# Sums of a state scan by accumulating fp32 transposes, B spread by transposes, and new piece orders

**Profile.** One profiled execution on the slowest core, in us unless ns is written; L12 is line 12 of the kernel. 1 busy time (PEld: TensorE's weight loads), 2 busy tenths in 40 slices (PEclk: granted clock), 3 DMA queues, 4 the chain that ended last, 5 costly groups with the idle time before them and its releaser, 6 DMA issues.

```text
span 192.9 us, 3180 instructions; the slowest of 8 cores (187.5 to 192.9 us)
## 1 busy us (share of the span) xinstructions
PE 171.9 (89%) x1054; PEld 125.7 (65%) x1054; DVE 145.4 (75%) x272; ACT 123.3 (64%) x320; POOL 105.5 (55%) x78
## 2 busy tenths in 40 slices
...
GB/s 115 82 234 173 229 229 247 210 124 125 112 98 108 98 40 212 337 144 0 0 3 2 0 2 0 3 0 3 0 0 5 0 0 5 0 3 0 0 17 92
DMA packets 8671, 14.73 MB, mean 76 GB/s; under 512 B 784, under 2 KB 4560, under 8 KB 8656
## 3 DMA queue, kind: packets, MB, share of 16 engines
...
...
## 4 chain that ended last, share of the span: by engine, by line
PE 52%; DVE 12%; issue 11%; ACT 9%; DMA 7%; POOL 6%; SPq 1%; POOLq 0%; DVEq 0%; ACTq 0%
PE ps L1038 24%; DMA gate<-bc_rows 7%; PE ps L1139 6%; DVE hs L875 5%; PE ps L1186 5%; POOL hs L497 4%; PE ps L1062 3%; PE ps L1173 3%; PE ps L1175 2%; PE ps L1174 2%; PE ps L1211 2%; POOL th L497 2%; ACT ps L744 2%; PE ps L1015 2%; DVE hid L933 1%
## 5 line engine op out<-in xcount | busy, mean ns | idle before, releaser
L744 ACT ACTIVATE ps<-delta,A_neg 128x255 f32<-128x255 f32 x64 | 27.3, 465 | 11.6 <-DVE hs L875 10.4
L1062 PE MATMUL ps<-hs,ident 128*128 128x512 f32 x48 | 28.7, 734 | 5.1 <-POOL hs L497 2.6
L875 DVE TENSOR_TENSOR_SCAN hs<-ps,hs 128x512 f32<-128x512 f32 x24 | 28.7, 1211 | 1.5 <-POOL hs L488 1.0
L690 POOL TENSOR_TENSOR rstd<-var_eps,half_neg 128x2 f32<-128x2 f32 (+1 forms) x10 | 6.8, 684 | 37.4 <-DVE var_eps L898 37.2
L815 ACT ACTIVATE P<-ps,nb 128x128 f32<-128x128 f32 (+1 forms) x64 | 24.3, 403 | 1.5 <-DVE nb L978 0.8
L497 POOL TENSOR_TENSOR hs<-hs,cs 128x1024 f32<-128x1024 f32 x7 | 16.5, 2363 | 14.0 <-DVE hs L875 14.0
L926 DVE SCALAR_TENSOR_TENSOR th<-th,ps 128x256 f32<-128x256 f32 x32 | 13.2, 415 | 11.2 <-ACT gate L773 10.1
L1062 PEld LDWEIGHTS ps<-hs,ident 128*128 128x128 f32 x48 | 9.8, 223 | 16.7 <-issue 12.5
L540 POOL TENSOR_TENSOR Kx<-k_parts,head 128x1024 fp32r<-128x1024 f32 x7 | 13.3, 1895 | 9.6 <-DVE k_parts L950 7.4
L1081 PE MATMUL ps<-o_ch,ident 32*128 32x256 f32 x40 | 14.3, 488 | 2.5 <-DVE hs L488 2.5
L978 DVE TENSOR_REDUCE nb<-ps 128x2 f32<-128x384 f32 (+1 forms) x24 | 13.8, 595 | 2.6 <-PE ps L1175 2.4
...
## 6 DMA issues: line engine op xcount, KB each, us to landing
...
```

The source lines that it names most:

```text
L744: last = act.activation(dA[g % len(dA)][:, h, 1:], delta[j][:, h, 1:], ACT.Exp, scale=A_neg[:, h, i:i + 1])
L875: dve.tensor_tensor_scan(flat, dA[(j * NS + i) % len(dA)].rearrange("p h t -> p (h t)"), flat, 0.0, ALU.mult, ALU.add).then_inc(scn.sem, 1)
L1062: last = nc.tensor.matmul(bankY[:], ident[:], hs_slots[(j * NP + n) % STATES][:, m] .rearrange("p h t -> p (h t)"), start=n == 0 and m == ...
```

**Old kernel.**

| what | value |
|---|---|
| time, median of 3 runs | 194.94 us (194.14 to 195.8) |
| the profiled execution: its time, span of its slowest core | 194.65 us, 192.9 us |
| busy over the span: TensorE, VectorE, ScalarE, GpSimd | 171.9, 145.4, 123.3, 105.5 us |
| scans on VectorE (24 of the 32 in one group) | 28.7 us, 1211 ns each |
| VectorE's first dbu begins, its last scan ends | 13.63 us, 87.59 us |
| VectorE's waits for a spread by TensorE, ahead of the pieces at 43.28 and 49.59 us | 1.39, 0.61 us |
| VectorE's wait ahead of its product at 30.10 us | 1.41 us |
| a low part of stage A on VectorE (84.69 us) | 0.66 us |
| eviction of B and C rows, later of the summed channels, by ScalarE | 0.38, 0.46 us |

**Task.**

```python
x_dbl = jnp.einsum('bld,ed->ble', x, x_proj_w)          # 128 + 16 + 16 rows
B = x_dbl[..., DT_RANK:DT_RANK + D_STATE]               # 16 states
C = x_dbl[..., DT_RANK + D_STATE:]
delta = softplus(einsum('blr,dr->bld', delta_r, dt_proj_w) + dt_proj_b)
dA = exp(delta[..., None] * A);  dBu = (delta * u)[..., None] * B[:, :, None, :]
h = dA_t * h + dBu_t                                    # for each token
y_t = jnp.einsum('bdn,bn->bd', h, C_t)                  # the sum over states
x = _layernorm(x + y + u * D)
```

**Patch.** Sum: the eight transposes of a unit's two products (2 states, 2 channel halves, 2 token halves; matmuls with `is_transpose` against the identity) accumulate in one PSUM bank, which so holds tokens on partitions. The term u times (D + 1) is four matmuls with the diagonal into the same bank ahead of them. ScalarE's copy, the tile `r_ch` and the "turn_in" transposes go; the first norm reads the bank itself.

Spread: B's rows are turned once per sequence to tokens on partitions (`b_turn`, two transposes and a copy), and a unit's rows are then spread by four transposes of a broadcast column in place of two matmuls with a broadcast column of the identity.

Orders: all three reductions `sizes` (mean of |W| of the ternary weights) are on ScalarE, where two were on VectorE; VectorE makes the product of unit 7 of sequence 0 in place of those of unit 2 of sequence 0 and unit 5 of sequence 1; GpSimd makes 15 of the 16 products instead of 14; the piece `A.low.0` of sequence 0 goes to GpSimd and `A.low.1` and `A.low.2` to VectorE; the first raw weight is loaded ahead of the first rows of C; PSUM banks are dealt anew, and so are many places in the lists behind the scan. Of the lists only the beginnings for the scan are shown.

```diff
     "act": """
-        0.P.bcproj 0.P.xproj 0.P.abs 1.P.xproj 0.P.exp 0.P.decay 0.P.ln 1.P.abs 1.P.bcproj 0.S.dA.0 0.S.dA.1
-        1.P.exp 0.S.dA.2 1.P.relu 1.P.ln 0.S.dA.3 0.S.dA.4 0.S.dA.5 0.S.dA.6 0.S.dA.7 0.S.dA.8 0.S.dA.9
-        0.S.ternary.0 0.S.dA.10 0.S.sizes.2 0.S.dA.11 0.S.dA.12 0.S.ternary.1 0.S.dA.13 0.S.dA.14 0.S.dA.15
-        1.S.dA.0 1.S.dA.1 1.S.dA.2 1.S.dA.3 0.S.sum 1.S.dA.4 1.S.dA.5 0.S.ternary.2 0.S.qkv 0.A.turn.0
...
+        0.P.bcproj 0.P.xproj 0.P.abs 0.P.b_turn 0.P.exp 0.P.ln 1.P.bcproj 0.P.decay 1.P.xproj 0.S.dA.0
+        0.S.dA.1 0.S.sizes.0 0.S.dA.2 0.S.dA.3 0.S.dA.4 1.P.abs 1.P.relu 0.S.dA.5 0.S.dA.6 0.S.dA.7 0.S.dA.8
+        0.S.dA.9 1.P.exp 0.S.sizes.1 1.P.ln 0.S.dA.10 0.S.dA.11 1.P.b_turn 0.S.dA.12 0.S.ternary.0 0.S.dA.13
+        0.S.dA.14 0.S.dA.15 0.S.sizes.2 1.S.dA.0 1.S.dA.1 0.S.ternary.1 1.S.dA.2 1.S.dA.3 1.S.dA.4
...
     "dve": """
-        0.P.relu 0.S.delta 0.S.dbu.0 0.S.state.0 0.S.dbu.1 0.S.state.1 0.S.sizes.0 0.S.state.2 0.S.state.3
-        0.S.state.4 0.S.dbu.3 0.S.state.5 0.S.state.6 0.S.scales.0 0.S.prod.2 0.S.dbu.4 0.S.state.7
-        0.S.state.8 0.S.sizes.1 0.S.state.9 0.S.scales.1 0.S.dbu.6 0.S.state.10 0.S.state.11 0.S.dbu.7
-        0.S.state.12 0.S.state.13 0.S.state.14 0.S.state.15 1.S.dbu.0 1.S.state.0 0.S.scales.2 1.S.state.1
-        1.S.state.2 1.S.state.3 0.A.norm.0 1.S.dbu.2 0.A.aggr.0 0.A.eps.0 1.S.state.4 0.A.apply.0
-        1.S.state.5 1.S.dbu.4 0.A.turn.0 1.S.state.6 1.S.state.7 0.A.ffn.0.0 0.A.gate.0.0 0.A.ffn.0.1
-        1.S.state.8 0.A.ffn.0.2 0.A.gate.0.1 1.S.state.9 0.A.gate.0.2 1.S.dbu.6 0.A.ffn.0.3 0.A.low.0
-        0.A.gate.0.3 1.S.state.10 0.A.ffn.0.4 0.A.ffn.0.5 0.A.gate.0.4 1.S.state.11 0.A.gate.0.5 0.A.ffn.0.6
-        1.S.state.12 0.A.gate.0.6 0.A.ffn.0.7 1.S.prod.5 0.A.gate.0.7 1.S.state.13 0.A.low.3 1.S.state.14
-        1.S.state.15 0.A.down.0.0 0.A.down.0.1 0.A.norm.1 0.A.aggr.1 0.A.eps.1 0.A.apply.1 0.B.turn.1
...
+        0.P.relu 0.S.delta 0.S.dbu.0 0.S.state.0 0.S.dbu.1 0.S.state.1 0.S.state.2 0.S.state.3 0.S.dbu.3
+        0.S.state.4 0.S.state.5 0.S.state.6 0.S.dbu.4 0.S.state.7 0.S.scales.0 0.S.state.8 0.S.state.9
+        0.S.dbu.6 0.S.state.10 0.S.state.11 0.S.state.12 0.S.dbu.7 0.S.state.13 0.S.state.14 0.S.scales.1
+        0.S.state.15 1.S.dbu.0 1.S.state.0 1.S.state.1 0.S.scales.2 0.S.prod.7 1.S.state.2 1.S.state.3
+        0.A.norm.0 1.S.dbu.2 0.A.aggr.0 0.A.eps.0 1.S.state.4 0.A.apply.0 1.S.state.5 0.A.turn.0 1.S.dbu.4
+        1.S.state.6 1.S.state.7 0.A.ffn.0.0 0.A.gate.0.0 0.A.ffn.0.1 0.A.gate.0.1 0.A.ffn.0.2 0.A.gate.0.2
+        1.S.dbu.6 0.A.ffn.0.3 0.A.gate.0.3 0.A.ffn.0.4 1.S.state.8 0.A.ffn.0.5 1.S.state.9 0.A.low.1
+        0.A.gate.0.4 0.A.gate.0.5 1.S.state.10 0.A.low.2 0.A.ffn.0.6 0.A.gate.0.6 0.A.ffn.0.7 1.S.state.11
+        0.A.gate.0.7 1.S.state.12 1.S.state.13 0.A.low.3 1.S.state.14 1.S.state.15 0.A.down.0.0 0.A.down.0.1
+        0.A.norm.1 0.A.aggr.1 0.A.eps.1 0.A.apply.1 1.A.norm.0 1.A.aggr.0 1.A.eps.0 0.B.turn.1 1.A.apply.0
...
     "pool": """
-        0.S.prod.0 0.S.dbu.2 0.S.prod.1 1.S.delta 0.S.prod.3 0.S.dbu.5 0.S.prod.4 0.S.prod.5 0.S.prod.6
-        0.S.prod.7 1.S.dbu.1 1.S.prod.0 1.S.prod.1 0.A.norm.0 1.S.dbu.3 1.S.prod.2 1.S.dbu.5 1.S.prod.3
-        0.S.low 1.S.dbu.7 0.A.low.1 1.S.prod.4 0.A.low.2 1.S.prod.6 1.S.prod.7 0.A.norm.1 1.A.norm.0
...
+        0.S.dbu.2 0.S.prod.0 0.S.prod.1 0.S.prod.2 0.S.dbu.5 0.S.prod.3 1.S.delta 0.S.prod.4 0.S.prod.5
+        0.S.prod.6 1.S.dbu.1 1.S.prod.0 1.S.prod.1 0.A.norm.0 1.S.dbu.3 1.S.prod.2 1.S.dbu.5 1.S.prod.3
+        0.S.low 0.A.low.0 1.S.prod.4 1.S.dbu.7 1.S.prod.5 1.S.prod.6 1.S.prod.7 0.A.norm.1 1.A.norm.0
...
@@ -148,7 +148,7 @@
 
 ORDERS = {engine: pieces_of(text)[0] for engine, text in ORDER_TEXT.items()}
 BANK_OF = dict(zip(*pieces_of(ORDER_TEXT["pe"])))
-BANK_Y = 2
+BANK_WARM = 2
 BANK_B = 4
 BANKS_DA = (5, 6, 7)
 SLOTS_B, SLOTS_C = 2, 4
@@ -223,7 +223,7 @@
 
         hs_slots = [hs[:, n] for n in range(3)] + [th2[:]]
         cs = [sb(f"cs{n}", [P, 2, T]) for n in range(2)] + [gate2[:, 0], gate2[:, 1]]
-        r_ch = sb("r_ch", [P, DH, T])
+        b_tok = sb("b_tok", [P, SEQS, TT, NS])
 
 
         x_tok = [sb(f"x_tok{j}", [P, TT, D]) for j in range(SEQS)]
@@ -287,7 +287,6 @@
         ternary = [w[:].rearrange("p k e -> p (k e)") for w in (w_up1, w_gate1, w_down1)]
 
         ps = [ctx.enter_context(nc.psum_tensor(f"ps{i}", [P, PSUM_COLS], F32)) for i in range(BANKS)]
-        bankY = ps[BANK_Y]
         dA = [ps[b][:].rearrange("p (h t) -> p h t", h=DH) for b in BANKS_DA]
         b_ps = ps[BANK_B][:].rearrange("p (m t) -> p m t", m=2)
 
@@ -319,6 +318,7 @@
         x_in = [sem(f"x_loaded_{j}") for j in range(SEQS)]
         drm, bcm = sig("dr_made", 1), sig("bc_made", 1)
         drc, bch = sig("dr_copied", 1), sig("bc_copied", 1)
+        btm, btc = sig("b_turned", 1), sig("b_turned_copied", 1)
         s_rows = [sem(f"bc_stored_{j}") for j in range(SEQS)]
         dtp = sig("dt_made", 1)
         sp = sig("softplus_steps", 2)
@@ -337,9 +337,7 @@
         ys = sig("y_summed", NP)
         s_w2_hi = sem("ffn2_weights_high")
         s_w2_lo = sem("ffn2_weights_low")
-        yc = sig("r_copied", 1)
-
-        tra = sig("r_turned", 1)
+
         dn = [None] + [sig(f"projected_{k}", (TT, 1, TT)[k - 1]) for k in (1, 2, 3)]
         rr = [None] + [sig(f"residual_added_{k}", (TT, 1, TT)[k - 1]) for k in (1, 2, 3)]
 
@@ -377,7 +375,7 @@
         def freed(kind, *at):
 
             if kind == "sum":
-                return yc, 1
+                return xn[0], 1
             if kind == "scales":
                 return Signal(s_scale, 0), SCALE_STEPS * at[0] + 1
             if kind == "xproj":
@@ -386,8 +384,8 @@
                 return bch, 1
             if kind == "dtproj":
                 return zp, 1
-            if kind == "turn_in":
-                return xn[0], 1
+            if kind == "b_turn":
+                return btc, 1
             if kind == "turn":
                 return xl[at[0]], 1
             if kind == "ffn":
@@ -413,8 +411,7 @@
 
         def holders(number):
 
-            return [p for p in ORDERS["pe"] if BANK_OF[p] == number
-                    or p[2] == "sum" and number == BANK_Y]
+            return [p for p in ORDERS["pe"] if BANK_OF[p] == number]
 
         def await_bank(number, *piece):
 
@@ -744,10 +741,10 @@
                         last = act.activation(dA[g % len(dA)][:, h, 1:], delta[j][:, h, 1:], ACT.Exp,
                                               scale=A_neg[:, h, i:i + 1])
                     last.then_inc(exa.sem, 1)
-                elif kind == "sum":
-                    ys.wait(act, j, NP)
-                    tra.wait(act, j - 1, 1)
-                    act.activation(r_ch[:].rearrange("p h t -> p (h t)"), bankY[:], ACT.Copy).then_inc(yc.sem, 1)
+                elif kind == "b_turn":
+                    btm.wait(act, j, 1)
+                    act.activation(b_tok[:, j].rearrange("p a n -> p (a n)"), bank(j, "P", kind)[:, 0:TT * NS], ACT.Copy
+                                   ).then_inc(btc.sem, 1)
                 elif kind == "turn":
 
                     k = at[0]
@@ -879,7 +876,7 @@
 
                     k, i, tiles = norm_part(*at)
                     if k == 0:
-                        tra.wait(dve, j, 1)
+                        ys.wait(dve, j, NP)
                     else:
                         rr[k].wait(dve, j, 1 if k == 2 else tiles.stop)
                     for t in range(tiles.start, tiles.stop):
@@ -1003,7 +1000,7 @@
 
             def rows_in(j, k, t):
 
-                return bank(j, "A", "turn_in")[:, t * D:(t + 1) * D] if k == 0 else x_tok[j][:, t]
+                return bank(j, "S", "sum", 0)[:, t * D:(t + 1) * D] if k == 0 else x_tok[j][:, t]
 
             pieces("dve", dve, piece, prepare)
 
@@ -1012,7 +1009,7 @@
 
             pe.wait_ge(s_warm, 1)
             for _ in range(WARM_UP):
-                nc.tensor.matmul(bankY[:], warm[:, 0:P], warm[:], start=True, stop=True)
+                nc.tensor.matmul(ps[BANK_WARM][:], warm[:, 0:P], warm[:], start=True, stop=True)
             pe.wait_ge(s_load[0], 16)
 
             def prepare(part):
@@ -1055,32 +1052,41 @@
                 elif kind == "sum":
 
                     n = at[0]
+                    blocks = [(h, t) for h in range(DH) for t in range(TT)]
                     if n == 0:
-                        await_bank(BANK_Y, j, "S", kind, n)
+                        y = take(j, "S", kind, n)
+                        for h, t in blocks:
+                            nc.tensor.matmul(y[:, t * D + h * P:t * D + (h + 1) * P], x_ch[j][:, h, t * P:(t + 1) * P],
+                                             d_diag[:, h], start=(h, t) == blocks[0], stop=False)
+                    y = bank(j, "S", kind, 0)
                     ch.wait(pe, j, n + 1)
                     for m in range(2):
-                        last = nc.tensor.matmul(bankY[:], ident[:], hs_slots[(j * NP + n) % STATES][:, m]
```

(78 more changed lines are left out.)

40 lines of the change are left out of this document (25 added, 15 removed).

**After the run.** The kernel now needs 3.5% less time.

The kernel after takes 188.14 us (median of 4 runs, 187.4 to 189.15) where the kernel before takes 194.95 us: a ratio of 0.9651 (95% interval 0.9608 to 0.9695). The profiled execution took 188.04 us, with a span of 186.3 us on its slowest core against 192.9 us. Some executions show a lower granted clock on some cores and take longer; all ratios here are formed without them, each to the kernel before measured beside it (193.7 to 195.0 us), and for the kernel with the old spreading only two of four runs are left, too few for an interval.

The account below looks back on a forecast made before the run. VectorE was taken to pace the scan until about 90 us, TensorE close second, and TensorE to bound the rest; -5.0 - 2.5 - 1.0 + 1.0 + 0.5 = -7.0 us gave 187.9 us, range 183 to 192 us.

Parts of the forecast that it names:

- VectorE's relief, -5.0 us: State scan: two size reductions of 2.26 us to ScalarE, one product fewer (1.2 us), one more low part (0.66 us): 5.0 us saved.
- Little of the 16 sums' saving is on the path: TensorE in the scan: sums save 1.1 us each at full clock, 18 us, mostly off the path as VectorE was busy.
- Waits, -2.5 us: VectorE in the scan: some 3 us of waits for TensorE's spreading and late products should mostly vanish, saving 2.5 us.
- The turn of B, +1.0 us: Start of the scan: turning B delays the first unit by about 1 us.
- The way behind the last sum, -1.0 us: Behind the last sum: dropping the copy and four transposes gives 1 us, mostly hidden by the first sequence's work.
- the way to end slower that the forecast held for the strongest: TensorE at half clock into the feed-forward, ScalarE's reductions delaying decays, GpSimd pacing the scan: 198 us.
- GpSimd crowded, +0.5 us: GpSimd in the scan: 15 products at 2.36 us crowd it, costing 0.5 us.

**Why the forecast met the time, and which of its steps missed.**

The forecast was 187.9 us (183 to 192), by a sum of -7.0 us; 188.14 us was measured, 6.8 us less than before (ratio 0.9651, 0.9608 to 0.9695). The main cause is as it was told, VectorE's shorter list in the scan, but the picture of two gains that add was wrong: neither half of the change gains anything by itself. On the slowest core VectorE's work in the scan fell by 4.55 us, and with two of its reductions put back the kernel lost 2.5 to 3.6 of the 6.8 us. With the transposes alone and the old lists the kernel took 1.0002 of the time before (0.9951 to 1.0053); with the new lists alone and the old matmuls 1.0147 (1.0108 to 1.0186); with both 0.9651.

- **VectorE's relief, -5.0 us: right.** On the slowest core its busy time from the first product with B to the end of the last scan went from 67.58 to 63.03 us, 4.55 us less. With two size reductions put back on it, that busy time was 67.30 us and the kernel took 0.9834 of the time before, so they are worth 3.6 of the 6.8 us by the ratios; by the times themselves, 190.62 against 188.14 us, it is 2.5 us. What the other moved pieces are worth one by one isn't shown. The Trainium skill, in "Perfetto Trace Analysis", section "Optimizing Scalar/DVE Operations", says that where DVE is saturated, moving work that either engine can do to ScalarE may pay. This case agrees, with 4.5 us off VectorE for 1.9 us per reduction on ScalarE and 2.5 to 3.6 us won.

- **"Little of the 16 sums' saving is on the path": the step that failed.** It holds for the old lists only (1.0002). VectorE relieved asks for B's spread rows sooner, and TensorE works through its list in order. With the new lists and the old matmuls VectorE asked for the rows of unit 4 at 24.7 us, where the kernel before began that piece at 31.25 us, and stood 3.90 us until 28.58 us, as the spread was queued behind one sum of 3.75 us, at half clock, and the term of u times (D + 1). With the transposes that sum took 1.51 us, or 1.97 us on cores where it ran at half clock throughout, the term was done before it, and VectorE began the same piece at 24.73 us without a wait. With the old matmuls it was idle for 10.2 us in the scan against 4.85 us with the transposes. So the short pieces of TensorE carry no gain of their own, but without them the new lists, as they stand, cost 1.5% instead of saving 3.5%. Both pieces count: with only the old spreading in the kernel after, VectorE waited 5.5 us for TensorE instead of 1.6 and the kernel took 0.99 of the time before (two runs), and with only the old sums it took 1.0271, up to 3.5 us of that by the place of one copy of ScalarE. Whether the two reductions alone, moved with the old lists and the old matmuls, would have gained was not measured.

- **Waits, -2.5 us: mis-sized.** Idle went from 6.38 to 4.85 us, 1.5 us. The wait of 1.41 us ahead of VectorE's product went, and the waits for spreads went from 2.0 to 1.6 us only; new are 1.7 us for decays, before the scans at 18.00 and 36.03 us. Ahead of the first, ScalarE had waited 1.54 us for a weight to arrive and reduced it in 1.91 us; around the second it was busy 9.97 us of 10 (30 to 40 us). With two reductions back on VectorE, 0.2 us of that wait were left.

- **The turn of B, +1.0 us: wrong in sign for the start.** The first product with B began at 12.40 us, 1.23 us earlier. Some 0.7 us of that are due to the PSUM banks: before, TensorE's second projection stood 0.55 us until ScalarE had emptied the bank of the first; now it has a bank of its own, and ScalarE takes its result at 7.08 us in place of 7.82 us. The turn's copy on ScalarE is only 0.20 us, and beside it the lists moved the second sequence's copy (0.38 us) and the making of A (0.22 and 0.23 us) behind the logarithm that VectorE waits for. With the transposes and the old lists the start was 13.55 us, against 13.63 us before, on the slowest cores, and 13.98 against 13.81 us as the mean of the eight, so the turn of B by itself costs some 0.2 us.

- **The way behind the last sum, -1.0 us: lost to the clock.** What lies behind the last scan took 105.3 us on every core before. After, it took 104.5 us on the four cores whose granted clock was 1.00 from 80 to 100 us, 0.8 us less, and 106.0 to 106.2 us on the four at 0.91, the slowest core among them. The missing copy and turn alone don't make the 0.8 us: with the transposes and the old lists it took 105.0 to 105.2 us on the seven cores at a clock of 0.99 or 1.00; what the rest owes to the lists isn't separated. Of the way to end slower that the forecast held for the strongest, TensorE falling to half clock, with decays delayed and GpSimd setting the pace, the clock's part did happen, at a price of 1.5 us on the slowest core. Why it fell on four cores and not on the others stays open: TensorE's busy time from 80 to 90 us is the same in both. The windows from 80 to 90 us, first of a core that ended at 183.8 us, then of the slowest (us; busy of matmuls, weight loads, VectorE, ScalarE, GpSimd; granted clock, where 1.00 is 2.4 GHz and 0.50 is 1.2 GHz; DMA share and GB/s):

```profile
80.00:90.00 10.00, 7.48 (x62) 6.80 (x61) 6.24 (x20) 4.43 (x6) 6.59 (x4) 1.00 0.01 2
```

```profile
80.00:90.00 10.00, 7.48 (x51) 6.80 (x51) 6.05 (x20) 2.40 (x2) 6.42 (x5) 0.85 0.01 2
```

- **GpSimd crowded, +0.5 us: not seen.** Its products still take 2.4 us each, and no wait of VectorE for a product or a dbu of GpSimd is left in the scan.

The misses nearly cancel on the slowest core, whose span fell by 6.6 us: 0.45 us less relief and 1.0 us less from the waits, 1.7 us behind the last scan that came out the other way, against a start 2.2 us better than forecast and 0.5 us that GpSimd did not cost. That the time was met so closely is luck in that part.
